# Two sign counts on ScalarE moved from layer 1's first steps into the end of layer 0

**Trace summary.** The page is one execution under the profiler, slowest core; times in us unless marked ns, Lnnn a source line. Parts: engine busy times, 40 slices in busy tenths (PEclk is TensorE's granted clock), DMA queues, the critical chain, the costliest instruction groups (busy, mean ns, idle before and its releaser), DMA issues.

```text
span 523.3 us, 9072 instructions
## 1 busy us (share of the span) xinstructions
PE 490.5 (94%) x3158; PEld 448.7 (86%) x3158; DVE 347.5 (66%) x683; ACT 223.9 (43%) x340; POOL 91.2 (17%) x218
## 2 busy tenths in 40 slices
PE   2889999999889999999978999999999999999993
PEld 1779999999778888888866999999999999999991
DVE  2678888798596888888745545566655455666643
ACT  4666767575544243343413334243333333343230
POOL 1212121053211211212210010111111111111112
PEclk9998999999999999999999999999999999999996
DMA  8999999950245342433400222222112222221100
GB/s 292 374 393 378 389 392 398 387 228 1 90 153 171 152 160 86 155 110 132 162 0 1 81 81 91 92 92 83 54 47 87 90 90 90 90 90 56 45 11 22
DMA packets 27311, 77.17 MB, mean 147 GB/s; under 512 B 1937, under 2 KB 18577, under 8 KB 20369
## 3 DMA queue, kind: packets, MB, share of 16 engines
q1 hardware_dynamic: 26432, 75.12, 39.6%
q10 hardware_dynamic: 848, 1.64, 0.9%
HBM read 74.66 MB, written 2.10 MB: 147 GB/s over the span
## 4 chain that ended last, share of the span: by engine, by line
PE 86%; DMA 7%; DVE 3%; ACT 2%; issue 1%; POOL 1%; POOLq 0%; SPq 0%; DVEq 0%
PE psum L1248 19%; PE psum L1405 6%; PE psum L1407 6%; PE psum L1406 6%; PE psum L1311 6%; PE psum L1309 6%; PE psum L1310 6%; PE psum L1393 5%; DMA column_pairs<-adjT_dram 5%; PE psum L1196 3%; PE psum L1200 3%; PE psum L1198 3%; PE psum L1428 3%; PE psum L1189 2%; PE psum L1232 1%; PE psum L1230 1%
## 5 line engine op out<-in xcount | busy, mean ns | idle before, releaser
L1248 PE MATMUL psum<-X,incidences 128*128 128x256 f32 x512 | 118.0, 379 | 0.1
L1248 PEld LDWEIGHTS psum<-X,incidences 128*128 128x128 f32 x512 | 93.9, 190 | 11.5 <-ACT X L631 0.5
L1405 PE MATMUL psum<-opA_hi,part_hi 128*128 128x256 f32 x256 | 75.6, 295 | 0.3 <-DVE ysum L1013 0.3
L722 ACT ACTIVATE part_hi<-psum 128x512 fp32r<-128x512 f32 x64 | 36.6, 597 | 87.7 <-PE psum L1393 87.2
L1407 PE MATMUL psum<-opA_hi,part_lo 128*128 128x256 f32 x256 | 72.4, 283 | 0.0
L1406 PE MATMUL psum<-opA_lo,part_hi 128*128 128x256 f32 x256 | 72.4, 283 | 0.0
L1196 PE MATMUL psum<-opA_hi,keyT_hi 128*128 128x256 f32 x192 | 57.6, 300 | 4.2 <-DVE opA_lo L800 4.2
L1200 PE MATMUL psum<-opA_hi,keyT_lo 128*128 128x256 f32 x192 | 54.9, 286 | 0.0
L1198 PE MATMUL psum<-opA_lo,keyT_hi 128*128 128x256 f32 x192 | 54.8, 286 | 0.0
L1309 PE MATMUL psum<-keyT_hi,q_hi 128*128 128x512 f32 x128 | 54.8, 428 | 0.0
L1311 PE MATMUL psum<-keyT_hi,q_lo 128*128 128x512 f32 x128 | 51.2, 400 | 0.0
(11 more groups left out here) (172 smaller groups left out, 976.2 us busy)
## 6 DMA issues: line engine op xcount, KB each, us to landing
raw<-adjT_dram SPq DMA_DIRECT2D x16, 1024.0 KB, 4.8
raw<-adj_dram SPq DMA_DIRECT2D x16, 1024.0 KB, 4.9
column_pairs<-adjT_dram SPq DMA_DIRECT2D x7, 1536.0 KB, 12.4
X<-adj_dram SPq DMA_DIRECT2D x8, 1024.0 KB, 12.3
incidences<-adj_dram SPq DMA_DIRECT2D x8, 1024.0 KB, 13.0
X<-adjT_dram SPq DMA_DIRECT2D x2, 1024.0 KB, 10.5
X<-x_dram SPq DMA_DIRECT2D x2, 1024.0 KB, 10.4
incidences<-adjT_dram SPq DMA_DIRECT2D x2, 1024.0 KB, 8.1
```

The source lines that it names most:

```text
L1248: last = nc.tensor.matmul(acc_weighted[s], inc[s][:, j * P:(j + 1) * P], X[:, j, :], start=j == 0, stop=j == TILES - 1)
L1405: nc.tensor.matmul(attended, hi, opA_hi[:, j, :], start=j == 0, stop=False)
```

**Starting point.**

- time, median of 3 runs: 526.15 us (523.98 to 526.52)
- the profiled execution: 525.1 us, span 523.3 us
- busy: TensorE, VectorE, ScalarE, GpSimd: 490.5, 347.5, 223.9, 91.2 us
- chain that ended last: TensorE 86%, DMA 7%, VectorE 3%, ScalarE 2%
- TensorE busy, 136 to 144 us: 6.43 of 8.00 us
- TensorE busy, 144 to 152 us: 5.86 of 8.00 us
- TensorE busy, 152 to 160 us: 8.00 of 8.00 us

**Reference program.**

```python
x = _layernorm(x + _L0_gnn_ref(x, adj, weight))        # relu(dinv * (adj + I) * dinv @ x @ W)
x = _layernorm(x + _L1_gnn_ref(x, adj))                # below
x = _layernorm(x + _L2_gnn_ref(x, adj, adj, ...))      # softmax attention with adj added to the scores
x = _layernorm(x + _L3_gnn_ref(x, adj, ...))           # masked attention, mask = 1 - max(adj, eye)

def _L1_gnn_ref(cur, incidence_m):
    mask = incidence_m > 0
    head = mask.astype(incidence_m.dtype)
    head = head / jnp.maximum(jnp.sqrt(jnp.sum(head * head, axis=-1, keepdims=True)), EPS)
    inc = incidence_m + head
    return (inc @ cur) / jnp.sum(inc, axis=-1, keepdims=True)
```

**Modification.** The sign count becomes a function. Tile 0's count is issued behind the copy of `wq_rows`, ahead of `norm_group(1)`; tile 1's behind `norm_group(3)`, ahead of `relu(HELD + 3)`. Steps 0 and 1 of layer 1 issue no count any more. The counts of tiles 2 to 15 stay where they are.

```diff
+            def signs_of(t, s):
+
+                act.wait_ge(L1[f"in{s}"], loaded(t, s))
+                wait(act, L1["signs"], t)
+                nc.scalar.activation(sign_out[:, :], raw[:, s, :], ACT.Sign, bias=below_one[:, :],
+                                     accum_out=signs[:, bass.ds(t, 1)]).then_inc(L1["signs"], 1)
...
             nc.scalar.activation(wq_rows[:, :, :], wq_rows_out, ACT.Copy).then_inc(F["wq_rows"], 1)
+            signs_of(0, 0)
             norm_group(1)
...
             norm_group(3)
+            signs_of(1, 1)
             relu(HELD + 3)
             norm_group(4)
...
-                    if q == 1 and active(t, 0):
-
-                        act.wait_ge(L1[f"in{s}"], loaded(t, s))
-                        wait(act, L1["signs"], t)
-                        nc.scalar.activation(sign_out[:, :], raw[:, s, :], ACT.Sign, bias=below_one[:, :],
-                                             accum_out=signs[:, bass.ds(t, 1)]).then_inc(L1["signs"], 1)
+                    if q == 1 and active(t, 0) and not (isinstance(t, int) and t < 2):
+                        signs_of(t, s)
```

**Outcome.** Run time went down by 0.91%.

The changed kernel took 519.6 us (median), the kernel before 524.11 us in the same comparison, in which nine runs of each were taken; the ratio is 0.9909, with a 95% interval from 0.9882 to 0.9937. That is 0.91% faster, 4.5 us between the medians. Two of the nine runs before (565.47 and 835.48 us) and one of the nine after (836.89 us) fell in a slower state of the chip, and the ratio leaves them out; the medians of the others are 523.98 and 519.46 us. The profiled execution after took 518.92 us, with a span of 517.1 us against 523.3 us.

A forecast was written before the change was run, and what follows sets the result against it. The prediction took TensorE to set the pace where the change acts, with two stops in layer 1's first steps: 1.56 + 2.14 = 3.70 us, so 526.15 - 3.7 = 522.4 us, range 520.2 to 524.4.

The forecast's parts named there:

- the second stop: TensorE in layer 1's first steps, idle 2.14 us for tile 0's normed rows; claimed to go, with 0.7 us to spare.
- the first stop: TensorE in layer 1's first steps, idle 1.56 us for tile 2's scaled diagonal; claimed to go, diagonal ready before 138.0 us.
- The gaps: ScalarE's idle stretches of 2.25 and 3.67 us; claimed to take two counts, some 2.1 us each, without holding up what follows.
- The strongest way to the other side: Tile 0's count starts late, delays layer 0's norms and TensorE's first sums, eating both stops: about 526 us; slower 0.03.

**Where the prediction held, and where it failed.**

**Main cause.** The kernel became faster because ScalarE now counts tile 0's signs in an idle gap of layer 0 (at 115.16 us), and no longer in layer 1's first steps (at 137.11 us), where the count held up both an operand of TensorE and the load of tile 2. From its first sum of layer 1 to its first product of the head weights, TensorE needed 21.46 us before and 17.30 us after, 4.16 us less, and 4.5 us lie between the medians of 524.11 and 519.6 us. With tile 0's count moved and tile 1's put back, the stretch was again 17.30 us and the time 519.1 us: tile 1's count is not needed for it.

**Two stops, named rightly.** The prediction said that TensorE stops 1.56 us for the diagonal of tile 2 (a scaled diagonal matrix that ScalarE makes and TensorE multiplies) and 2.14 us for the normed rows of tile 0 (which VectorE makes), that both stand behind tile 0's count, and that both go. Both went. The late load of tile 2 weighs more. That load waits for the count, because it overwrites the slot that the count reads: it was issued at 139.4 us, behind the count, before the change, and at 129.3 us after it. VectorE's in-order program waits for the load, and the norm that TensorE needs stands behind it. With the diagonal alone made early, the second stop grew to 4.21 us, TensorE went on no earlier (17.05 us after its first sum of layer 1, against 16.82 us) and the time was that of before (ratio 1.0016, 0.9987 to 1.0046). With the loads free and the diagonal alone made late, only the first stop came back, the stretch was 19.05 us and the time 521.22 us: the early load is worth 21.46 - 19.05 = 2.41 us by itself, the early diagonal 19.05 - 17.30 = 1.75 us behind that. So the diagonal's 1.56 us is a gain only once the load is early too. The prediction's way of adding two stops holds for removing both; as two independent prices it would have been wrong.

**The gaps held.** The strongest way to the other side was that tile 0's count, with 0.15 us to spare, would delay the norms of layer 0. After the change ScalarE still sat idle 0.26 us in front of those norms, waiting for GpSimd. Likewise 1.67 us stayed free behind tile 1's count.

**The smaller step that failed: the size of a stop.** The prediction took the idle times as the whole price, 1.56 + 2.14 = 3.70 us. The stretch shrank by 4.16 us. In the changed kernel a matmul's row in the trace is longer than the distance to its successor: one sum's row has 379 ns, while 24 sums and nothing else put the next instruction 141.72 - 136.54 = 5.18 us later, 216 ns each. Idle time is counted from the end of the last row, so each stop costs 379 - 216 = 163 ns more than it shows, 0.33 us for both. The rest comes with the restart: the pair of diagonal products took 139.86 - 139.54 = 0.32 us behind the stop, 0.22 us without it, and the transposes 0.25 us against 0.22 us. The Trainium skill, Perfetto Trace Analysis, "Tensor Engine Instruction (MATMUL, LD_WEIGHTS)", says that a matmul's end in the profile is estimated, not observed; rows of 379 ns that start 216 ns apart agree with that, in that their ends do not show when TensorE could go on. The first stop put back alone, by the late diagonal, shows the same: 1.47 us idle, 1.75 us longer.

**The larger step that failed: the base.** The prediction subtracted its 3.7 us from 526.15 us, the median of three runs between 523.98 and 526.52 us. Over 19 later runs the same kernel's median was 524.11 us. Of the 2.8 us between the forecast (522.4) and the measured time (519.6), 526.15 - 524.11 = 2.04 us is this, 4.16 - 3.70 = 0.46 us is the size of the stops, and some 0.3 us stays unassigned, well inside the interval of the ratio (0.9882 to 0.9937, 2.9 us wide). The prediction named this spread as its larger doubt, but a range set around 526.15 less 3.7 allowed too little for three runs of a kernel whose runs spread over 5.8 us (520.77 to 526.58 us in those 19).

**What was not the change.** The first profiles of the two kernels differ by 6.2 us in span. Of that, 1.48 us lies in layer 0, ahead of anything that was moved: the copy that ScalarE begins at 113.28 us before the change begins at 111.81 us after it, and the first moved count only at 115.16 us. Earlier in layer 0, from 40 to 44 us, the kernel before had a granted clock of 0.57 to 0.58 of full speed. Profiled again, it began layer 1 at 129.31 us and the changed kernel at 130.77 us, the other way round. Another 0.5 us or so lies behind the stretch; from the first head-weight product to the end, the seven profiles, of the two kernels (two each) and the three trial kernels, need between 370.2 and 372.5 us: the three of kernels that count tile 0 in layer 1 371.3, 372.4 and 372.5 us, the four of kernels with the early count 370.2 to 371.5 us. TensorE stops 3.2 us at the end of layer 1 in all seven, and behind that stop the granted clock stayed down about twice as long in the profiles of 372.4 and 372.5 us as in the five others. Whether the change has a part in that, seven profiles do not show.

**What to carry to other kernels.**

A side result that only a late check reads can still hold back the main path, when it reads a slot that the next load overwrites: look at every wait of the load, not only at the consumer with the most work. When two stops follow each other, ask when the second would end if the first were gone; here only the one that ended last had a price of its own until its cause was gone. Add to TensorE's idle time the overlap that its rows hide (0.16 us a stop here), and take a base from more than three runs when they differ by a good part of the gain in question (2.5 us against 3.7 us here).

**What the runs showed of the hardware.**

The spread between runs of one kernel goes with TensorE's granted clock. Of 19 runs of the kernel before, the four with a mean clock of 0.979 took 526.3 to 526.6 us, and the five with 0.991 or 0.992 took 520.8 to 522.8 us. A short stop at the same place of layer 0 was followed by a lower clock in one profile of the kernel and not in the other. Windows of the kernel before, the first profile (columns: window, length, PE busy, granted clock, DMA share, GB/s):

```profile
38.00:40.00 2.00, 0.39 (x4) 1.00 0.97 386
40.00:42.00 2.00, 1.83 (x9) 0.57 1.09 355
42.00:44.00 2.00, 2.00 (x10) 0.58 1.13 362
```

And the same kernel profiled again:

```profile
38.00:40.00 2.00, 0.71 (x6) 1.00 0.95 385
40.00:42.00 2.00, 2.00 (x17) 1.00 1.08 355
42.00:44.00 2.00, 2.00 (x18) 1.00 1.12 355
```

TensorE was busy a little longer there the second time (0.71 against 0.39 us), but the kernel with the early diagonal was busy for 0.40 us in the same window and also kept 1.00.

After the 4.21 us stop of the kernel with the early diagonal the clock stood at 0.50 of full speed, which is 1.2 GHz, until it was back at 1.00 in the window from 153 us; after the stops of 1.56 and 2.14 us at the same place of the kernel before it stayed at 1.00, 2.4 GHz. The Trainium skill, TensorE: Matmul & The Clock Gate, "What's actually happening", calls the throttled state the default, which activity releases, and says that the transition varies from run to run; the windows of the two profiles agree, 0.57 against 1.00 at the same place. Whether the kernel before also loses clock behind its two stops in some of its runs, which would make the change worth more than the 4.16 us of its profile, stays open: both of its profiles show 1.00 there.
